# One PSUM bank for the side transposes, two side items per attention step, and earlier x1 transposes in the FFN

### What is the reference?

```python
# per batch row: x is 4096 x 1024, 16 heads of 64, FFN width 4096
def attn(x):                        # causal
    q, k, v = split(x @ w_qkv)
    p = softmax(where(causal, q @ k.T / 8, min))
    return (p @ v) @ w_out
def ternary_linear(x, w):
    a = mean(abs(w)); w_t = sign(w) * (abs(w) > 0.5 * a)
    return (x / (rms(x) + 1e-8)) @ w_t.T
x = layernorm(x + attn(x))
x = layernorm(x + ternary_linear(gelu(ternary_linear(x, w_up)), w_down))
```

### What was edited?

Side transposes of stage 2 all go to the first bank of mmp. In chunk 1 (nj = 8) drain_in takes two items a step; pend_in is no longer drained by name at p = 1 (in all larger chunks it is empty by then). drain_end takes two items a step up to nj = 20 instead of nj = 12. In stage 3 up_trans(i + 2) moves from behind the first down round of tile i to ahead of its first hidden transposes.

```diff
@@ emit_qtrans (the same in the chunk 0 copy of it)
-                    mk = "mm6" if tt % 2 == 0 else "mm7"
-                    mo = 1024 * (tt % 2)
-                    t.wait(st2[mk])
+                    t.wait(st2["mm6"])
                     for ch in range(8):
-                        t.transpose(mmp_b[:, mo + 128 * ch:
-                                          mo + 128 * ch + 128],
+                        t.transpose(mmp_b[:, 128 * ch:128 * ch + 128],
...
-                                  mmp_b[:, mo:mo + 1024].rearrange(
+                                  mmp_b[:, 0:1024].rearrange(
...
-                    st2[mk] = ("qxTe", ti)
+                    st2["mm6"] = ("qxTe", ti)
@@ emit_proj_trans
-                    mk = "mm6" if tt % 2 == 0 else "mm7"
-                    mo = 1024 * (tt % 2)
-                    t.wait(st2[mk])
+                    t.wait(st2["mm6"])
...
-                    st2[mk] = ("aTe", ti)
+                    st2["mm6"] = ("aTe", ti)
@@ the loop over the steps
-                            if pend_in and (p == 0 and k >= 2 or p == 1):
+                            if p == 0 and k >= 2:
                                 drain_in()
+                                if nj <= 8:
+                                    drain_in()
                             elif p >= 1 and k >= 2 and (k % 2 == 0
                                                         or nj <= 16):
                                 drain_end(p - 1,
-                                          budget=(2 if nj <= 12 else 1))
+                                          budget=(2 if nj <= 20 else 1))
@@ down_part
-                def down_part(i, mid=None):
+                def down_part(i):
...
                     hround(0)
                     hround(1)
                     dround(0)
-                    if mid is not None:
-                        mid()
                     hround(2)
@@ the loop over the tiles
-                    down_part(i, mid=((lambda i2=i + 2: up_trans(i2))
-                                      if i + 2 < NT else None))
+                    if i + 2 < NT:
+                        up_trans(i + 2)
+                    down_part(i)
```

More of the change, by code:

```diff
@@ L655, in phase2 @@
                                    x_hbm[128 * ti:128 * ti + 128, :])
-                            mk = "mm6" if tt % 2 == 0 else "mm7"
-                            mo = 1024 * (tt % 2)
                             t.wait(("xb2", ti))
                             t.wait(("c", 6))
-                            t.wait(st2[mk])
+                            t.wait(st2["mm6"])
                             for ch in range(8):
                                 t.transpose(
-                                    mmp_b[:, mo + 128 * ch:
-                                          mo + 128 * ch + 128],
+                                    mmp_b[:, 128 * ch:128 * ch + 128],
                                     xb2[:, ti % 2, 128 * ch:128 * ch + 128],
```

### What does the profiler show before the change?

One profiled execution on the slowest core, in us unless ns is written; L12 is line 12 of the kernel. 1 busy time (PEld: TensorE's weight loads), 2 busy tenths in 40 slices (PEclk: granted clock), 3 DMA queues, 4 the chain that ended last, 5 costly groups with the idle time before them and its releaser, 6 DMA issues. The chain is left out here.

```text
span 3396.5 us, 52712 instructions; the slowest of 8 cores (3376.6 to 3396.5 us)
## 1 busy us (share of the span) xinstructions
PE 2637.6 (78%) x19808; PEld 1320.2 (39%) x19808; DVE 971.1 (29%) x2483; ACT 1851.1 (55%) x2165; POOL 116.0 (3%) x231
## 2 busy tenths in 40 slices
PE   5996465767777777787778888243799999999998
PEld 2443222333333343343344444122344444444444
DVE  5443353443332323212211101545311111111111
ACT  2553122556576877877887886446443343434333
POOL 0000000000000000000000000000000000000000
PEclk9998677777778888968888755565799999999999
DMA  6766301010201001001000000443211111111111
GB/s 135 156 155 141 48 1 50 19 50 7 51 14 38 26 1 51 14 1 38 26 1 14 32 7 1 149 130 131 65 47 47 32 47 47 44 35 47 47 32 38
DMA packets 54922, 171.26 MB, mean 50 GB/s; under 512 B 6545, under 2 KB 6546, under 8 KB 54674
## 3 DMA queue, kind: packets, MB, share of 16 engines
q1 hardware_dynamic: 37730, 134.33, 12.6%
q0 software_dynamic: 16944, 33.56, 6.7%
HBM read 167.87 MB, written 33.55 MB: 59 GB/s over the span
## 5 line engine op out<-in xcount | busy, mean ns | idle before, releaser
L38 ACT ACTIVATE p_sb<-sc,negC 128x1024 bf16<-128x1024 f32 (+3 forms) x1152 | 1158.7, 1041 | 502.4 <-PE pvB L38 482.7
L38 PE MATMUL sc<-QT,KT 64*128 64x512 bf16 (+3 forms) x2304 | 521.4, 445 | 179.0 <-ACT p_sb L38 174.8
L38 PE MATMUL dwn<-wdnT,hTs 128*128 128x512 bf16 x2048 | 460.1, 380 | 31.7 <-ACT hTs L38 31.7
L38 PE MATMUL upq<-wupT,x1Ts 128*128 128x512 bf16 x2048 | 453.6, 380 | 6.5 <-DVE x1Ts L38 2.0
L38 PE MATMUL pvA<-VS,p_sb 128*128 128x65 bf16 x4224 | 369.4, 213 | 36.7 <-DVE p_sb L38 23.4
L38 PE MATMUL pvB<-VS,p_sb 128*128 128x65 bf16 x4224 | 371.1, 214 | 10.5 <-DVE attO L38 10.4
L38 PEld LDWEIGHTS pvA<-VS,p_sb 128*128 128x128 bf16 x4224 | 217.0, 106 | 366.3 <-issue 361.9
L38 ACT ACTIVATE h_sb<-upq,r_all 128x512 bf16<-128x512 f32 x256 | 175.2, 685 | 227.2 <-PE upq L38 224.2
L38 PEld LDWEIGHTS upq<-wupT,x1Ts 128*128 128x128 bf16 x2048 | 198.4, 98 | 256.2 <-issue 22.9
L38 PEld LDWEIGHTS dwn<-wdnT,hTs 128*128 128x128 bf16 x2048 | 196.0, 98 | 257.5 <-issue 39.8
L38 PEld LDWEIGHTS sc<-QT,KT 64*128 64x128 bf16 x2304 | 131.6, 96 | 365.0 <-issue 335.8
(11 more groups left out here) (107 smaller groups left out, 1881.3 us busy)
## 6 DMA issues: line engine op xcount, KB each, us to landing
wr<-w_up SPq DMA_DIRECT2D x64, 512.0 KB, 5.0
wr<-w_down SPq DMA_DIRECT2D x64, 512.0 KB, 4.4
xb<-x POOLq DMA_DIRECT2D x64, 256.0 KB, 4.6
xfy<-x SPq DMA_DIRECT2D x32, 512.0 KB, 3.4
x1spill<-xfy SPq DMA_DIRECT2D x32, 512.0 KB, 2.6
x1f<-x1spill SPq DMA_DIRECT2D x32, 512.0 KB, 5.4
out<-outs SPq DMA_DIRECT2D x32, 512.0 KB, 6.3
x1b<-x1spill POOLq DMA_DIRECT2D x32, 256.0 KB, 3.6
```

The source lines that it names most:

```text
L38: getattr(self.real, op)(*args, **kw))
```

### How fast was the old version?

| | |
|---|---|
| median of 3 runs | 3398.55 us (3394.39 to 3450.89) |
| profiled execution, its own time | 3398.05 us |
| span of the profiled core (slowest of 8) | 3396.5 us |
| spans of the 8 cores | 3376.6 to 3396.5 us |
| TensorE matmul busy | 2637.6 us (78%) |
| ScalarE busy | 1851.1 us (55%) |
| VectorE busy | 971.1 us (29%) |
| granted TensorE clock, stage 2 (1300 to 1700 us) | 0.82 |
| granted TensorE clock, stage 2 (1700 to 2100 us) | 0.67 |
| granted TensorE clock, stage 3 (2500 to 3390 us) | 1.00 |

### Faster or slower?

New time over old: 1.0125, so slower.

The changed kernel is slower: 3434.13 to 3439.38 us against 3391.72 to 3398.55 us before, a ratio of 1.0125 (95% interval 1.0111 to 1.0140), or about 42 us. It had been forecast at 3408 us, 3388 to 3428.

What follows compares the result with a forecast made beforehand. In attention it took ScalarE and TensorE as both near the limit, with TensorE bounding every step that carries side work. The terms summed as 3398.5 + 18 - 8 = 3408.5 us; it predicted 3408 us, 3388 to 3428.

Steps and rivals of the forecast that it cites:

- The wait term: Chunks of 16 and 20 key blocks: 60% of 16 norms become new TensorE waits of 1.9 us, 18 us, an upper size.
- I take 18 as likely: Attention stage: of up to 28 us from waits, lost idle time and single bank, 18 us likely, part hiding behind exponentials.
- Lost idle time: Attention: some 40 merged side items each lose one step's idle time of 0.15 us, 6 us.
- The single transpose bank: Attention: a transposed tile waits 0.69 us for the previous copy, counted 6 times in chunks 0, 1 and the end, 4 us.
- The moved x1 transposes: Last stage: down matmuls start about 0.25 us sooner plus the moved transposes, over 30 tiles, -8 us.
- The strongest way to the other side: Moved transposes fill the whole 0.95 us wait in the last stage (28 us), bunching costs nothing: 3370 us.

### Why was the prediction wrong?

**The main cause.** Raising the budget to two side items a step in the chunks of 16 and 20 key blocks cost most of the loss. With that line alone the kernel was at 1.0089 of before (30 us); with the whole change it is at 1.0125 (42 us), and with that one line put back at 1.0042. The two chunks took 34.9 us more, and most of that is longer matmul time at a lower granted clock: on the slowest core the same 1389 and 1709 matmuls of the two chunks were busy for 27.6 us more of the 34.4 us that it lost there, at a mean clock of 0.76 and 0.74 instead of 0.80 and 0.84, where 0.5 is 1.2 GHz and 1.0 is 2.4 GHz.

In the chunk of 20 a wait starts it. The copy of Q, its square and the norm matmul (which sums up the squares) come in one step, right behind a LayerNorm in VectorE's order, and TensorE stands still for 5.1 us in each of head pairs 3 and 4. Behind the wait the clock is near the lower of its two levels (0.55 and 0.58 in the mean of these head pairs), score pairs take 0.61 us instead of 0.39, and the steps without side work that follow don't bring it back within the head pair. With sixteen useless matmuls put into each of the two waits the clock there was 0.93, and each head pair took 3.5 us less; with the LayerNorm moved away from the copy, the waits fell below 1 us and the chunk took 12.2 of its 26.3 us less.

In the chunk of 16 the waits of the norms fell (12.5 us in total before, 9.8 after), and still its matmuls were busy for 7.75 us more. There the clock fell in the steps that the bunching had left without side work. That this is what lowers it is read from the traces; no run changed it by itself.

The Trainium skill, in "TensorE: Matmul & The Clock Gate", section "HAM oscillation — how this bites in real kernels", describes the same cycle for waits on a DMA: each wait drops the clock, and the work behind it pays. The trace agrees, with a wait for VectorE in the DMA's place: 5.10 us of idle time and then score pairs of 0.61 us.

**The step that failed.** The prediction priced the bunching by waits and lost slack only, "Of the 16 norms of these two chunks I take 60% to be new waits: 16 x 0.6 x 1.9 = 18 us, an upper size", and 6 us for the slack. What was missing is the clock, which stands in no term of the sum and goes with most of the 34.9 us, as said above. The windows of before already showed it at 0.67 to 0.84 over the attention stage, so a step that adds idle time there, or takes matmuls away, could not be priced at one clock. The wait term itself was too large: on the slowest core the waits of the norms in the two chunks rose from 19.3 to 25.4 us, by 6 us. Ten of the 16 had waited before, all eight of the chunk of 16 among them, so only six could be new; in the chunk of 20 the waits rose from 6.8 us (2 times) to 15.6 us (8 times), in the chunk of 16 they fell.

"I take 18 as likely, since part of the waits hides behind the exponentials" went the wrong way as well: the two chunks lost 34.9 us, above the 28 us that had been called the most for the whole stage. The exponentials didn't hide the wait of 5.10 us, since the next scores stood behind the norm in TensorE's order: ScalarE idled 3.15 us ahead of a pair of exponentials before that wait had even begun, and another 4.77 us ahead of the next.

Both sides of the sum were short: all that lies outside the two chunks had been forecast at 4 - 8 = -4 us and came out at about +10.

**Lost idle time, 0.15 us for each of 40 items merged into another step, 6 us.** This wasn't isolated. It lies below the scatter that the clock makes: the same head pair of the same kernel took 25.2 us at a clock of 0.91 on one core and 27.5 us at 0.63 on another.

**The single transpose bank, 4 us.** Right in kind, somewhat too small. From the last exponential to the start of stage 3 it was 49.6 us before and 53.5 after (medians), 52.2 with the budget put back and 49.7 with the budget alone; the chunk of 8 key blocks, with two items a step at its start, added 3.2 us together with the bank.

**The moved x1 transposes, -8 us.** Right in direction, too large, because the saved wait came back as another. The 0.95 us wait for the hidden copy fell to 0.16 us, but the second hidden round waits 0.50 us for the x1 copy in the bank that the two share, and the x1 transposes that once stood without a wait between two rounds now take their time in front. Measured were 983.0 against 978.6 us, 4.4 us over 30 tiles or 0.15 us each instead of 0.25; but the part of stage 3 before its first down matmul got 3.3 us longer. In the kernel with the budget alone, where the x1 transposes stayed, it was 1.5 us longer too. Some 2 us are the first set of x1 transposes, which now stands there and waits 0.94 us for the copy of the last weight tile: from the last weight transposes to the first down matmul it took 5.1 us instead of 3.1. The net is 1 us.

**The strongest way to the other side** (the moved transposes fill the whole wait, 28 us, and the bunching costs nothing) didn't come, for both reasons.

**Open.** The three smaller parts together leave 0.42% (14 us) by the ratio, and 11 us when one execution of 3431.11 us is left out; by the medians of the stretches they make about 10 us in the changed kernel's profile. Some 3 of these 10 belong to the budget, though no side item of the last chunk was bunched by it: from its first to its last exponential that chunk took 323.0 us before and 322.1 with the budget put back, but 325.9 in the changed kernel and with the budget alone. Its first head pair, where the clock was 0.67 on all eight cores of the changed kernel and on two of the kernel before, holds this. Open is also what holds the other 14.1 us that the chunk of 20 lost, besides the LayerNorm's wait: its head pair 2 grew by 12.2 us, and the 18.5 side matmuls that came to it, its idle time and its clock changed together.

### What carries over to other kernels?

Side work placed between the steps of a loop is there to be spread. Merging it leaves bare steps behind, in which the matmul clock can fall, and a long wait inside the bunch costs twice, as idle time and as a lower clock for the steps that follow; look at the granted clock stretch by stretch before pricing a matmul. When a matmul waits for a short operation of another engine, look at what stands ahead of that operation in its engine's order (here a LayerNorm that itself waited for ScalarE): moving that away took 12.2 us off the chunk, moving the matmul one step later 3.4, with the kernel no faster. And moving a transpose into a wait gains only what its bank doesn't give back.

### What did the runs show of the hardware?

One and the same stretch of work ran at different mean clocks on the cores of one execution: in the changed kernel the same head pair ran at 0.91 in 25.24 us on one core and at 0.63 in 27.52 us on another (windows of the changed kernel, head pair 1 of chunk 4, cores 5 and 4):

```profile
1068.10:1093.34 25.24, 19.47 (x206) 9.99 (x204) 7.26 (x26) 20.57 (x24) 1.37 (x3) 0.91 0.25 64
```

```profile
1064.80:1092.32 27.52, 24.32 (x206) 12.01 (x204) 7.21 (x26) 21.33 (x24) 1.36 (x3) 0.63 0.22 59
```

These means are mixtures of the two levels. On core 4 the clock fell in the middle of the head pair, among bare steps, with idle times of 0.26 and 0.35 us ahead of the last two score pairs of 0.39 us and of 0.24 us ahead of the first of 0.61 us:

```profile
1068.10:1074.86 6.76, 5.47 (x52) 2.56 (x50) 2.48 (x7) 4.34 (x8) 0.00 (x0) 0.98 0.44 124
1076.86:1092.32 15.46, 13.92 (x126) 7.29 (x124) 2.63 (x9) 13.18 (x13) 0.00 (x0) 0.50 0.01 2
```

So steps with nothing but scores and PV can hold the high clock (head pair 5 of that chunk, 0.94) or lose it. In the last chunk it was up through the bare steps of head pair 2 (0.95 in the changed kernel), fell within two us of the start of head pair 3, behind an idle time of 0.86 us, and stayed at 0.50 for the five head pairs without side work, before and after (40 to 41 us for 32 steps). And 32 matmuls more made the chunk of 20 key blocks 5.9 us shorter, which no count of instructions or busy time would have suggested.
